# Correlation on two row halves, its sums on POOL, exponentials masked in place on DVE, row statistics on ScalarE

## The edit

FFT of q is taken of the normalised rows (`q`, made by ScalarE) and not by scaled matrices with a bias. Its matmuls put the spectrum's real part of column half 0 in PSUM rows 0 to 63 and of half 1 in rows 64 to 127, the imaginary part beside them, so the products `P` have half as many columns per part, and POOL adds and subtracts them into `QK` (128x256 each). The correlation then contracts over 64 rows per matmul, with the two column halves in the two row halves, in two PSUM banks. The softmax exponentials are written back over the correlation in PSUM, and DVE multiplies them by (left2 == NEG) into `W`; before, ScalarE took exponentials of both and POOL subtracted them. Statistics of both norms come from ScalarE passes with accumulation over 1024 columns, the sum of x2 from DVE's accumulator; before, DVE's batch statistics. The small differences dtop, nmax and shift go from POOL to DVE. The copies of the low-rank output (`ffn`) come later in ScalarE's slot.

```diff
-    C1 = np.concatenate([alt, 2 * np.cos(even), one, 2 * np.cos(even)]) / L
-    C2 = np.concatenate([zero, 2 * np.sin(even), zero, -2 * np.sin(even)]) / L
+    CR = np.concatenate([alt, 2 * np.cos(even)] * 2) / L
+    CI = np.concatenate([zero, 2 * np.sin(even)] * 2) / L
...
-        FD = [sb(f"FD{i}", [128, L]) for i in range(2)]
-        bq = [sb(f"bq{i}", [128, 1]) for i in range(2)]
+        q = [sb(f"q{i}", [128, GW]) for i in range(2)]
...
-        K = [sb(f"K{i}", [128, GW]) for i in range(2)]
-        Ks = [sb(f"Ks{i}", [128, GW]) for i in range(2)]
-        QK = sb("QK", [128, 2, GW])
+        KQ = [sb(f"KQ{i}", [128, 3, HALF]) for i in range(2)]
+        P = sb("P", [128, 4, HALF])
+        QK = [sb(f"QK{p}", [128, HALF]) for p in "RI"]
...
+        left2 = sb("left2", [128, NT, L])
+        W = [sb(f"W{i}", [128, NT, L]) for i in range(2)]
...
-        left2 = [sb(f"left2{i}", [128, NT, L]) for i in range(2)]
-        E = [sb(f"E{i}", [128, NT, L]) for i in range(2)]
...
-        pC = ps("pC", [128, NT, L])
-        pT = ps("pT", [128, GW])
+        pC = [ps(f"pC{i}", [128, NT, L]) for i in range(2)]
...
+        pLow, pZ = pL[:, 0:LOWN], pL[:, 256:384]
+        corr = [pC[t // 2][:, t % 2, :] for t in range(NT)]
+        nmax = pC[0][:, 2, 0:NT]
...
-                    wait(sp, v_QK, 2 * (s - 1))
-                    sp.dma_start(K[k][0:64, :], UR[r][0:64, :]).then_inc(d_k[r], 16)
-                    sp.dma_start(Ks[k][64:128, :], UR[r][0:64, :]).then_inc(d_k[r], 16)
+                    wait(sp, v_P, 2 * (s - 1))
+                    for h in range(2):
+                        sp.dma_start(KQ[k][64 * h:64 * h + 64, 1, :], UR[r][0:64, halves[h]]).then_inc(d_k[r], 16)
...
                     wait(sp, a_UI, s + 1)
-                    sp.dma_start(K[k][64:128, :], UI[r][0:64, :]).then_inc(d_k[r], 16)
-                    sp.dma_start(Ks[k][0:64, :], UI[r][0:64, :]).then_inc(d_k[r], 16)
+                    for h in range(2):
+                        again = UI[r][0:64, halves[h]].rearrange("p (a c) -> p a c", a=1).broadcast_to([64, 2, HALF])
+                        sp.dma_start(KQ[k][64 * h:64 * h + 64, 0:3:2, :], again).then_inc(d_k[r], 16)
...
+            def spectrum(s):
+                wait(pe, a_q, s + 1)
+                wait(pe, v_P, 2 * s)
+                for p in range(2):
+                    for h in range(2):
+                        last = mm(pQ[64 * h:64 * h + 64, halves[p]], M["FQ"][:, 64 * p:64 * p + 64],
+                                  q[s % 2][:, halves[h]], start=True, stop=True)
+                last.then_inc(t_Q, 1)
+            def correlation(c):
+                wait(pe, g_QK, 2 * (c + 1))
+                wait(pe, v_W, 2 * c)
+                for t in range(2):
+                    for p, k in enumerate(("CR", "CI")):
+                        for h in range(2):
+                            rows = slice(64 * h, 64 * h + 64)
+                            last = mm(corr[2 * h + t], QK[p][rows, tiles[t]], M[k][rows, :],
+                                      start=(p == 0), stop=(p == 1))
+                last.then_inc(t_C, 1)
...
-                    transposed(f)
...
-                if there(c):
-                    wait(pe, v_QK, 2 * (c + 1))
-                    wait(pe, a_E, c)
-                    for t in range(NT):
-                        mm(pC[:, t, :], QK[:, 0, tiles[t]], M["C1"], start=True, stop=False)
-                        last = mm(pC[:, t, :], QK[:, 1, tiles[t]], M["C2"], start=False, stop=True)
-                    last.then_inc(t_C, 1)
+                    wait(pe, v_z, f // 2 + 1)
...
                 if there(s):
                     wait(pe, a_UR, s + 1)
                     split_product(pU[:, :], MS["UI"], ctx_halves).then_inc(t_UI, 1)
+                if there(c):
+                    correlation(c)
...
-                    wait(pe, g_W, 2 * (g + 1))
+                    wait(pe, v_W, 2 * (g + 1))
+                    if there(s):
+                        wait(pe, a_UI, s + 1)
                     for t in range(NT):
-                        last = nc.tensor.transpose(pT[:, tiles[t]], E[g % 2][:, t, :], M["I"])
+                        last = nc.tensor.transpose(pU[:, tiles[t]], W[g % 2][:, t, :], M["I"])
                     last.then_inc(t_WT, 1)
...
-                    wait(pe, a_FD, s // 2 + 1)
-                    wait(pe, v_QK, 2 * s)
-                    mm(pQ[:, :], FD[s // 2 % 2][:, :], X[:, columns(s)], start=True, stop=True).then_inc(t_Q, 1)
+                    spectrum(s)
...
+            def mean(j):
+                wait(act, d_x[j % 2], 16 * (j // 2 + 1))
+                wait(act, g_nb1, j - 1)
+                act.activation(squares[:, :], X[:, j * D:(j + 1) * D], ACT.Copy, scale=1.0 / D,
+                               accum_out=mean1[j % 2][:, :]).then_inc(a_mean1, 1)
...
+            def deviation2(j):
+                wait(act, g_nm2, j + 1)
+                act.activation(squares[:, :], x2[j % 2][:, :], ACT.Square, bias=nm2[:, :],
+                               accum_out=ss2[:, :]).then_inc(a_ss2, 1)
+            def normalised(n):
+                wait(act, g_nb1, n // 2 + 1)
+                wait(act, t_Q, n - 1)
+                act.activation(q[n % 2][:, :], X[:, columns(n)], ACT.Identity, bias=nb1[n // 2 % 2][:, :],
+                               scale=rs1[n // 2 % 2][:, :]).then_inc(a_q, 1)
...
-                    act.copy(WThl[0][:, :], pT[:, :]).then_inc(a_WThi, 1)
-                    act.copy(WT[:, :], pT[:, :]).then_inc(a_WT, 1)
...
+                    act.copy(WThl[0][:, :], pU[:, :]).then_inc(a_WThi, 1)
+                    act.copy(WT[:, :], pU[:, :]).then_inc(a_WT, 1)
+                if s % 2 == 0 and there(s + 2):
+                    mean(s // 2 + 1)
+                if s % 2 == 1 and there(n) and s >= 0:
+                    deviation(n // 2)
...
+                if there(c):
+                    wait(act, v_shift, c + 1)
+                    for k in range(NT):
+                        last = act.activation(corr[k], corr[k], ACT.Exp, bias=shift[c % 2][:, k:k + 1])
+                        if k % 2:
+                            last.then_inc(a_E, 1)
+                if h % 2 == 1 and there(h):
+                    deviation2(h // 2)
                 if f % 2 == 1 and there(f) and f // 2 < BY_POOL:
                     for b in range(2):
                         wait(act, g_out, f - 2 + b)
                         wait(act, t_F, f + b)
                         act.copy(ffn[:, cols[b]], (pWr, pWi)[b][:, :]).then_inc(a_F, 1)
-                if there(c):
...
-                    wait(act, g_shift, c + 1)
-                    for k in range(NT):
...
-                    wait(act, v_left2, NT * (c + 1))
-                    for k in range(NT):
-                        last = act.activation(left2[c % 2][:, k, :], left2[c % 2][:, k, :], ACT.Exp,
-                                              bias=shift[c % 2][:, k:k + 1])
-                        if k % 2:
-                            last.then_inc(a_left, 1)
+                if there(n):
+                    normalised(n)
...
+            def rstd(j):
+                wait(pool, a_ss1, j + 1)
+                pool.tensor_scalar(ve1[:, :], ss1[:, :], 1.0 / D, EPS, ALU.mult, ALU.add).then_inc(g_ve1, 1)
+                wait(pool, g_ve1, j + 1)
+                wait(pool, a_q, 2 * (j - 1))
+                pool.tensor_tensor(rs1[j % 2][:, :], ve1[:, :], power[:, :], ALU.pow).then_inc(g_rs1, 1)
+                wait(pool, g_rs1, j + 1)
+                pool.tensor_scalar(nb1[j % 2][:, :], mean1[j % 2][:, :], -1.0, rs1[j % 2][:, :],
+                                   ALU.mult, ALU.mult).then_inc(g_nb1, 1)
...
+                if there(c):
+                    for p, op in enumerate((ALU.add, ALU.subtract)):
+                        wait(pool, v_P, 2 * c + p + 1)
+                        wait(pool, t_C, c)
+                        pool.tensor_tensor(QK[p][:, :], P[:, 2 * p, :], P[:, 2 * p + 1, :], op).then_inc(g_QK, 1)
...
-                if s % 2 == 1 and there(n):
-                    rstd(n)
...
-                if there(c):
...
-                    pool.tensor_tensor(dtop[:, :, :], highest, top[:, :, 0:1].broadcast_to([128, NT, TOPK]),
-                                       ALU.subtract).then_inc(g_dtop, 1)
-                    pool.tensor_scalar(nmax[:, :], top[:, :, 0], -1.0, None, ALU.mult).then_inc(g_nmax, 1)
...
-                if there(c):
...
-                    pool.tensor_tensor(shift[c % 2][:, :], nmax[:, :], lnsum[:, :], ALU.subtract).then_inc(g_shift, 1)
+                if s % 2 == 1 and there(n):
+                    rstd(n // 2)
                 if e % 2 == 1 and there(e):
                     wait(pool, v_lrec, e // 2 + 1)
                     pool.tensor_tensor(rs2l[:, :], rs2[:, :], lrec[:, :], ALU.mult).then_inc(g_rs2l, 1)
+                if h % 2 == 1 and there(h):
+                    j = h // 2
+                    wait(pool, v_x2, h + 1)
...
```

(168 more changed lines are left out.)

42 lines of the change are left out of this document (13 added, 29 removed).

## The program it belongs to

```
x:(16,128,1024)  ctx:(16,128,1024)  A:(8,16,1024)  B:(8,1024,16)  Wr:(8,1024)  br:(8,)     all float32
q = layernorm(x)                               # over the 1024 columns
qf, kf = fft over the 128 rows of q, ctx       # each (sequence, column) by itself
corr = ifft(qf * conj(kf)).real                # 128 lags
w, idx = top_k(corr, 9);  w = softmax(w)
x = x + sum_i w[i] * ctx[min(idx[i] + row, 127)]
n = layernorm(x)
scores = 8 * softmax(n @ Wr.T + br)            # over the 8 heads
x = x + 2 * sum_h scores[h] * (n @ A[h].T) @ B[h].T
```

## Baseline

| | before |
|---|---|
| median of 3 | 413.38 us (411.88 to 413.7) |
| profiled execution, own time | 410.17 us |
| its span | 407.6 us |
| PE / DVE / POOL / ACT busy | 350.5 / 334.6 / 286.6 / 219.9 us |
| chain that ended last | POOL 41%, PE 30%, DVE 11%, issue 7%, ACT 6% |
| granted clock, 60 us on | 1.00 |
| DVE: QK, each of 2 per slot | 738 and 742 ns |
| DVE: row statistics, 512 columns, 2 per slot | 684 and 695 ns |
| DVE: PW product, 512 columns | 681 ns |
| ACT: exponentials of pC, 4 tiles | 1.15 us |
| ACT: exponentials of left2, one tile of 4 per slot | 412 ns |
| ACT: PSUM copy of 512 columns | 587 ns |
| PE: correlation, 16 matmuls, first start to last start | 202.21 to 203.87 us |

### One profiled run, no edit

One profiled execution on the slowest core, in us unless ns is written; L12 is line 12 of the kernel. 1 busy time (PEld: TensorE's weight loads), 2 busy tenths in 40 slices (PEclk: granted clock), 3 DMA queues, 4 the chain that ended last, 5 costly groups with the idle time before them and its releaser, 6 DMA issues.

```text
span 407.6 us, 6398 instructions
## 1 busy us (share of the span) xinstructions
PE 350.5 (86%) x1792; PEld 250.1 (61%) x1792; DVE 334.6 (82%) x1116; ACT 219.9 (54%) x626; POOL 286.6 (70%) x401
## 2 busy tenths in 40 slices
PE   5566899989899898989899898989899898988875
PEld 2364566666666676666666576666666576665543
DVE  3057899989797989979797989979797989979763
ACT  2316565665655566665655566665655566654401
POOL 1114788787787968777787968777787968776630
PEclk9869999999999999999999999999999999999999
DMA  6834534325253543525254543525353333212102
GB/s 222 221 81 111 141 87 111 84 75 155 79 156 104 148 112 68 147 72 155 80 155 105 148 112 69 142 76 155 81 155 103 105 103 86 71 26 79 52 0 103
DMA packets 20418, 44.16 MB, mean 108 GB/s; under 512 B 4120, under 2 KB 5144, under 8 KB 20384
## 3 DMA queue, kind: packets, MB, share of 16 engines
q1 hardware_dynamic: 20384, 43.76, 39.6%
HBM read 18.52 MB, written 8.39 MB: 66 GB/s over the span
## 4 chain that ended last, share of the span: by engine, by line
POOL 41%; PE 30%; DVE 11%; issue 7%; ACT 6%; DMA 3%; SPq 1%; POOLq 0%; DVEq 0%; ACTq 0%
POOL RI L545 10%; POOL X L524 8%; PE pO L380 7%; DVE QK L718 5%; POOL WTlo L552 5%; POOL E L588 5%; PE pC L354 4%; PE pC L355 3%; PE pL L299 3%; PE pQ L371 3%; POOL Clo L564 2%; DMA Ks<-UI 2%; POOL rs L582 2%; POOL rs L533 2%; ACT ffn L484 2%
## 5 line engine op out<-in xcount | busy, mean ns | idle before, releaser
L545 POOL TENSOR_TENSOR RI<-PW 128x512 f32<-128x512 f32 x64 | 80.2, 1273 | 10.7 <-DVE PW L652 10.7
L354 PE MATMUL pC<-M_sb,QK 128*128 128x128 f32 x256 | 53.6, 292 | 28.9 <-DVE QK L718 28.1
L588 POOL TENSOR_TENSOR E<-E,left 128x256 f32<-128x256 f32 x64 | 45.6, 733 | 29.4 <-ACT left L504 29.4
L380 PE MATMUL pO<-RI,M_sb 128*128 128x512 f32 x128 | 61.5, 598 | 4.0 <-POOL RI L545 3.9
L354 PEld LDWEIGHTS pC<-M_sb,QK 128*128 128x128 f32 x256 | 39.5, 195 | 34.4 <-DVE QK L718 33.4
L355 PE MATMUL pC<-M_sb,QK 128*128 128x128 f32 x256 | 50.2, 278 | 0.0
L500 ACT ACTIVATE E<-pC,shift 128x128 f32<-128x128 f32 x128 | 36.6, 369 | 22.9 <-POOL shift L570 22.9
L552 POOL TENSOR_TENSOR WTlo<-WT,WThi 128x512 fp32r<-128x512 f32 x32 | 40.6, 1270 | 5.3 <-ACT WT L472 4.1
L299 PEld LDWEIGHTS pL<-ABT,xT 128*128 128x128 f32 x256 | 34.2, 190 | 15.7 <-issue 14.3
L564 POOL TENSOR_TENSOR Clo<-CTX,Chi 128x512 fp32r<-128x512 f32 x31 | 40.1, 1294 | 3.6 <-ACT Chi L464 3.6
L504 ACT ACTIVATE left<-left,shift 128x128 f32<-128x128 f32 x128 | 41.1, 412 | 0.0
(11 more groups left out here) (126 smaller groups left out, 869.1 us busy)
## 6 DMA issues: line engine op xcount, KB each, us to landing
X<-in_x SPq DMA_DIRECT2D x16, 512.0 KB, 4.4
CTX<-in_ctx SPq DMA_DIRECT2D x15, 512.0 KB, 3.6
out<-X SPq DMA_DIRECT2D x13, 512.0 KB, 5.0
K<-UR SPq DMA_DIRECT2D x32, 128.0 KB, 2.2
Ks<-UR SPq DMA_DIRECT2D x32, 128.0 KB, 2.3
K<-UI SPq DMA_DIRECT2D x32, 128.0 KB, 2.2
Ks<-UI SPq DMA_DIRECT2D x32, 128.0 KB, 2.4
out<-X SPq DMA_DIRECT2D x6, 256.0 KB, 2.0
```

What stands on the lines that cost most here:

```text
L354: mm(pC[:, t, :], QK[:, 0, tiles[t]], M["C1"], start=True, stop=False)
L380: last = mm(pO[:, :], M[k], RI[p][:, :], start=(p == 0), stop=(p == 1))
L545: pool.tensor_tensor(RI[p][:, :], PW[:, of, :], PW[:, of + 1, :], op).then_inc(g_RI, 1)
L588: pool.tensor_tensor(E[c % 2][:, at, :], E[c % 2][:, at, :], left2[c % 2][:, at, :], ALU.subtract).then_inc(g_W, 1)
```

## Forecast, written ahead of the run

POOL and DVE were taken to bound a pair of slots together, with POOL's QK sums newly standing ahead of the correlation. 413.4 + 17 (13 pairs) - 7 (last three pairs) = 423 us, range 402 to 438 us.

## Timing with the edit

Run time went up by 4.7%.

| | before | changed |
|---|---|---|
| median | 412.63 us (410.79 to 413.7, 4 runs) | 432.17 us (428.83 to 434.04, 4 runs) |
| ratio | 1 | 1.0469 (1.0381 to 1.0558) |
| span of the profiled execution | 407.6 us | 432.2 us |
| PE / DVE / ACT / POOL busy | 350.5 / 334.6 / 219.9 / 286.6 us | 357.4 / 313.3 / 254.2 / 273.1 us |
| pair of slots, start of x2 of group h = 1 to that of h = 27 | 13 pairs of 22.95 us in the mean | 13 pairs, 23.88 us in the mean: six of 23.2 to 23.5, seven of 24.3 to 24.5 |

A forecast was written before the change was run, and what follows sets the result against it.

The forecast's parts named there:

- DVE loses 0.25 us of work per slot and a wait of 1.91 us for etop, worth 2.4 us per pair: On DVE: batch statistics and QK's bias go, W comes; etop no longer stands behind the ffn copies; gain 2.4 us per pair.
- A new wait at the head of the odd slot, 9.0 us from x2 to the maxima in place of 5.5: Head of every odd slot: the correlation comes about 9.0 us after x2, so DVE idles some 3.6 us more.
- The sum was 24.3 us per pair: Pair of slots: 9.0 + 7.7 + 7.6 = 24.3 us, some 1.3 us longer than before.
- POOL's chain sets that wait: Between x2 and correlation: POOL's variance and power end at 3.7 us, two results at 6.2, two QK sums at 7.7.
- The 13 pairs with results on POOL lose 17 us: Pairs with results on POOL: each some 1.3 us longer, 17 us over the 13.
- The last three pairs give 7 us back: End of the kernel: the last three pairs keep the gain on DVE and return some 7 us.
- The strongest case for the other side: POOL's free time takes statistics pass and results; 2.4 us per pair come through, kernel 385 to 400 us; chance of faster 0.25.

## Looking back

### Why the prediction was right on the side and partly wrong on the path

The main cause of the slowdown is ScalarE's new pass over x2, 1.16 us and 0.21 us to read the sum, once per pair of slots, in the place where it stands: between the end of x2 and both things that the next correlation needs, the bank that the ffn copies free for PE, and POOL's variance, results and QK sums. DVE starves behind it, and behind PE's gap of 2.24 us the granted clock falls to half in eight of 13 pairs. With the pass cut to 8 columns, which leaves the variance of the second norm out, and nothing else changed, it took 0.84 us less and the kernel 409.8 us in place of 432.2, no more than before the change (412.6). With the whole pass, but the ffn copies ahead of it and the QK sums ahead of the variance, the kernel took 399.1 us.

- **DVE loses 0.25 us of work per slot and a wait of 1.91 us for etop, worth 2.4 us per pair.** Right in kind, the work sized too small: DVE's busy time fell by 21.3 us in 32 slots, 0.67 us each, and the wait for etop behind the ffn copies does not appear any more. From the maxima of the odd slot to the end of x2 in the even slot DVE needs 14.8 us (221.13 to 235.92), where 15.3 was forecast.
- **A new wait at the head of the odd slot, 9.0 us from x2 to the maxima in place of 5.5.** Right in place and near in size: 9.67 us in the slow pairs, those with half clock, 8.45 us in the others (260.27 to 268.72). The sum was 24.3 us per pair; measured were 24.4 and 23.2.
- **POOL's chain sets that wait.** This step failed as it was told. The forecast had variance, two results and the QK sums end 7.7 us after x2; they end 7.2 us after it, but in the slow pairs PE is not ready then. The ffn copies, moved behind the pass, hold the product of the weights, and the correlation stands behind that product and behind the two spectrum products of the next group in PE's program. With the QK sums made ahead of the variance and the results, and nothing else moved, the slow pairs stayed at 24.4 us, where POOL's chain as the only limit was expected to give 21.5 to 22. In the pairs at full clock POOL's sums do come last, but PE is free only 0.3 us earlier. The forecast counted the ffn copies as a gain only, as they no longer delayed etop, and did not ask who waits for them on the other side: PE.
- **The clock was left out.** PE's gap of 2.24 us stands in the 13 pairs with an ffn copy and is followed by half clock in eight of them, and these are 1.2 us longer. With eight products of 128x512 in the gap, whose results are not used, the kernel took 424.0 us in place of 432.2, and these 13 pairs 9.4 us less. That the 9.0 us came so near the 9.67 us of the slow pairs is in part luck: POOL's sums were forecast 0.5 us too late, and this stood in for a part of PE's delay.
- **The 13 pairs with results on POOL lose 17 us.** They lose 16.9 us, and that is luck too. The first 12 lose 11.7 us, 1.0 us each in place of 1.3. The thirteenth loses 5.2 us, as the kernel before takes only 19.26 us there.
- **The last three pairs give 7 us back.** Wrong. From x2 of h = 29 on, 1.0 us are lost. The 7 us were three times the gain on DVE, and most of that gain is the wait for etop behind the ffn copies. With the last results on DVE there is no such copy, so the kernel before does not wait there either and had nothing to give back. Its waits ahead of x2 of h = 27 and of h = 29:

```profile
359.65 0.19 DVE L688 TENSOR_REDUCE stop<-etop 128x4 f32<-128x36 f32 x1 [2.51 <-ACT etop L488]
...
378.92 0.18 DVE L688 TENSOR_REDUCE stop<-etop 128x4 f32<-128x36 f32 x1
```

- **Not foreseen: 6.3 us at the head.** POOL waits 2.27 us, up to 58.7 us, until ScalarE has rounded B to its high part, then takes the low part of B (1.29 us), and the QK sums, whose products are there from 57.0 us, wait behind it, as POOL's slot has them in this order; from 20 to 60 us the granted clock was 0.79, against 0.92 before. With the QK sums moved ahead x2 of h = 1 starts at 63.3 us, in place of 67.7 (61.4 before), with the clock still at 0.81, so the order on POOL is worth 4.3 of the 6.3 us; the rest was not taken apart.

So 413.4 + 17 - 7 = 423 became, from the profiled spans, 407.6 + 6.3 (head) + 0.4 (the pair from h = 1 to h = 3) + 16.9 + 1.0 = 432.2. The strongest case for the other side, sums and statistics in time that POOL has free and a kernel of 385 to 400 us, was within reach, though not by the change as made: with both moves, ffn copies ahead of the pass and QK sums ahead of the variance, the kernel took 399.1 us, 3.2% below the kernel before.

The correlation in row halves did bring what it could on PE: from its first start to the start of the next product its 16 matmuls over 64 rows take 1.09 us (219.93 to 221.02), where the 16 over 128 rows took 1.80 us (202.21 to 204.01). By the Trainium skill, "TensorE: Matmul & The Clock Gate", part 3 on packing small matmuls, products in different row groups of the array run concurrently; the trace agrees: in mid-run four matmuls start every 0.22 us where two did, and the two ends leave 0.61 of the time in all. The kernel gained little by it. Before, the correlation ran while DVE was at work on PW; now DVE waits for it in every odd slot of these pairs, and its 1.12 us stand in the chain.

### What to carry to other kernels

When work moves to an engine that is half idle, look at where it stands in that engine's program and who waits for what comes behind it; here 0.84 us less on ScalarE in each pair of slots, on an engine busy 59% of the time, was worth 22 us. When two chains meet in one operation, shorten both before judging either: the ffn copies moved alone cost 22 us, the QK sums moved alone gave 5, both gave 33. Before a gain is counted for every stage, look whether the wait that it removes is there in the last ones too. Where TensorE gets a new gap, read the granted clock behind it, and price the products there at the lower level.

### What the runs showed of the hardware

A gap of 2.24 us on PE was followed by half clock in eight of the 13 pairs of the changed kernel that have it and by full clock in the other five, with the same work around it; with the QK sums moved ahead the gap stayed and the count was again eight and five. With the ffn copies moved alone PE had a gap of 2.31 us ahead of the correlation, and the clock fell behind it in each of 13 pairs. After gaps of 1.1 us (both moves) and 1.4 us (the short pass) it fell in no steady pair. Eight products of 128x512 in the gap kept the clock at 1.00, and the kernel got 8.2 us faster. ScalarE took 837 ns in the mean for 512 columns with a scale and a bias per row, from SBUF, where a plain copy of 512 columns out of PSUM took 587 ns.
